# A photonic attention layer and a routed expert layer on one core: a chunk's rows, the last blank fills and the tail's value signs, weight loads, output and last rows put in another order

**Profiler page.** One profiled execution on the slowest core, in us unless ns is written; L12 is line 12 of the kernel. 1 busy time (PEld: TensorE's weight loads), 2 busy tenths in 40 slices (PEclk: granted clock), 3 DMA queues, 4 the chain that ended last, 5 costly groups with the idle time before them and its releaser, 6 DMA issues.

```text
span 538.6 us, 12133 instructions
## 1 busy us (share of the span) xinstructions
PE 431.7 (80%) x3688; PEld 351.5 (65%) x3689; DVE 364.0 (68%) x1008; ACT 269.1 (50%) x483; POOL 304.7 (57%) x364
## 2 busy tenths in 40 slices
PE   5493998899986995868425779999999999999930
PEld 2242835774674454757215669999999999997520
DVE  5968045887679687975961863888766666666742
ACT  5873265359544644022204457777666666563200
POOL 8820230023003047777777777777777775777874
PEclk9797579859976698565857899999999999999975
DMA  8239847958865119256997256777777777754132
GB/s 200 53 135 220 258 151 241 109 204 314 203 66 196 40 54 246 65 112 160 316 262 256 95 166 225 227 221 223 221 232 226 229 224 222 222 182 155 45 107 58
DMA packets 107996, 96.20 MB, mean 179 GB/s; under 512 B 34482, under 2 KB 82866, under 8 KB 107954
## 3 DMA queue, kind: packets, MB, share of 16 engines
q1 hardware_dynamic: 94290, 61.95, 44.0%
q0 software_dynamic: 12800, 33.57, 18.9%
q10 hardware_dynamic: 864, 0.14, 0.2%
HBM read 44.25 MB, written 51.38 MB: 178 GB/s over the span
## 4 chain that ended last, share of the span: by engine, by line
PE 51%; DVE 14%; POOL 12%; DMA 11%; issue 7%; ACT 3%; SPq 1%; DVEq 0%; POOLq 0%
PE bank L645 14%; POOL slot_rows L98 12%; PE bank L665 10%; PE bank L626 5%; PE bank L656 5%; PE bank L1757 4%; DMA kbd<-k_strips 3%; DMA vbd<-slot_rows,rows 2%; PE bank L1741 2%; DVE x L542 2%; PE bank L1742 2%; PE bank L1737 1%; PE bank L1745 1%; PE bank L1744 1%; DMA q_strips<-wall 1%
## 5 line engine op out<-in xcount | busy, mean ns | idle before, releaser
L98 POOL DMA_INDIRECT slot_rows<-xn,rows x128 | 130.8, 1022 | 64.1 <-issue 38.4
L426 POOL DMA_INDIRECT vbd<-slot_rows,rows x128 | 127.5, 996 | 42.7 <-issue 29.9
L645 PE MATMUL bank<-wall,amp 128*128 x512 | 89.3, 318 | 7.7 <-DVE sh_hid L511 4.2
L931 POOL DMA_DIRECT2D slot_rows<-pos x32 | 17.6, 561 | 117.7 <-ACT wall L1534 91.1
L645 PEld LDWEIGHTS bank<-wall,amp 128*128 128x128 f32 x512 | 78.2, 194 | 9.0 <-issue 8.8
L665 PE MATMUL bank<-wall,amp 88*128 x512 | 67.9, 275 | 0.5 <-DVE qs L517 0.5
L511 DVE TENSOR_TENSOR sh_hid<-ex,bank 128x176 f32<-128x176 f32 x128 | 42.2, 336 | 36.7 <-ACT ex L446 30.1
L665 PEld LDWEIGHTS bank<-wall,amp 88*128 88x128 f32 x512 | 62.6, 192 | 1.3 <-issue 1.2
L437 ACT ACTIVATE amp<-bank 128x512 f32<-128x512 f32 x64 | 38.1, 596 | 38.6 <-PE bank L626 38.6
L1757 PEld LDWEIGHTS bank<-qs,kbd 128*32 128x32 f32 x1024 | 47.1, 208 | 10.5 <-DMA kbd<-k_strips 7.6
L1757 PE MATMUL bank<-qs,kbd 128*32 128x16 f32 x1024 | 47.6, 250 | 7.8 <-DMA kbd<-k_strips 6.7
(11 more groups left out here) (273 smaller groups left out, 716.2 us busy)
## 6 DMA issues: line engine op xcount, KB each, us to landing
slot_rows<-pos POOLq DMA_DIRECT2D x32, 512.0 KB, 5.3
kbd<-slot_rows SPq DMA_DIRECT2D x64, 256.0 KB
slot_rows<-qs SPq DMA_DIRECT2D x64, 256.0 KB
wall<-in_wpack SPq DMA_DIRECT2D x22, 256.0 KB
q_strips<-wall SPq DMA_DIRECT2D x16, 256.0 KB, 3.2
qs<-q_strips SPq DMA_DIRECT2D x16, 256.0 KB
k_strips<-wall SPq DMA_DIRECT2D x8, 256.0 KB, 3.5
kbd<-k_strips SPq DMA_DIRECT2D x16, 128.0 KB, 6.7
```

The costliest lines, as they stand in the source:

```text
L98: g.indirect_dma_start(out=slots_d[m // 2][:, :], out_offset=at_k, in_=xn2[:, i, :], in_offset=None)\
L426: nc.gpsimd.indirect_dma_start(out=back[:, m % BACK, :], out_offset=None, in_=slots_d[q // 2][:, :], in_offset=at_k).then_inc(back_in[m % ...
L645: ins = t.matmul(bank[bk + n // 2][:, n % 2 * 2 * NI:(n % 2 + 1) * 2 * NI], slot_xT[:, r4 % 2, n * P:(n + 1) * P], up_cols[:, :, bass.ds(a ...
```

**Old kernel.**

| | us |
|---|---|
| median of 3 runs (537.82 to 540.37) | 539.09 |
| the profiled execution | 540.38 |
| its span, first to last instruction | 538.6 |

**Reference program.**

```python
# 2 x 1024 tokens of 128 values, all float32
def _forward(query, ...):                       # attention
    q, k, v = split(query @ W_qkv.T + b_qkv)    # 8 heads of 16
    qq, kq, vq = encode(q), encode(k), encode(v)        # normed, times a phase
    q_ent, k_ent = entangle(qq), entangle(kq)           # DEPTH = 3 steps along the heads
    coh = exp(1j * angle(sum(vq over heads)))           # a sign, per token and channel
    for c in range(4):                                  # circuits
        scores = abs(pattern(q_ent, k_ent)) ** 2 * SCALING
        w = sqrt(softmax(scores) + 1e-12) * cos(...)
        co = (w @ vq) * coh
        final += sup_w[c] * clip(abs(co), 1e-6, 1) * exp(1j * angle(co))
    return real(final) @ W_out.T + b_out

def _route(x):                                  # 8 experts of 64
    scores = sigmoid(x @ gate_w.T); choice = scores + gate_bias
    # the best 4 of 8 groups by their two best, then the best 8 experts
    return weights, normed, times 2.5
x = x + attention(layernorm(x))
h = layernorm(x)
x = x + sum over experts of rw * (silu(h @ Wg.T) * (h @ Wu.T)) @ Wd.T + shared(h)
```

**Modification.** Nothing is added to or taken from the work: instructions and DMAs are the same, their order and a few waits differ.

- POOL, last stage: the last five blank fills (27 to 31) no longer wait for chunk 3's first controls; they come behind `bias(3)` and wait for `r_ps` of chunk 1 (the end of `weigh(1)`), and `bias(3)` no longer stands behind them.
- DVE, last stage: `rows_of_slots(0)` stands right behind `slots(0)` instead of behind `entangle(3, 1)`; `sign_values(3)` moves from the tail into the last stage, ahead of `scores(1)`.
- DVE, tail: `residual(2)` and `moments(2)` go ahead of or right behind `pattern_less_max(3)`; the last two quarters of `amplitudes(3)` go behind `groups`.
- SP, tail: chunk 3's values go ahead of `measured(2)`; the waits between weight parts are gone, and ten pairs of up weights instead of six go ahead of `measured(3)`.
- PE, tail: `output(2)` goes ahead of `max_back(3)`, `tile_rows(0)` behind it; `transpose_xn2(2)` goes ahead of `sums_back(3)`; `transpose_xn2(3)` goes ahead of the first tile's turn, on ACT its copy too.

```diff
-BLANKED = (..., ((15, 21), (21, 27), (0, 0)), ((27, 32), (0, 0), (0, 0)))
+BLANKED = (..., ((15, 21), (21, 27), (0, 0)))
+LAST_BLANKS = (27, 32)
...
         @block.sync
-            measured(NCHUNK - 2)
             values_out(NCHUNK - 1)
             values_in(NCHUNK - 1)
+            measured(NCHUNK - 2)
...
-            sp.wait_ge(mb_ready, NCHUNK)
             for a in range(D_EARLY, NE, D_STEP):
                 down_weights(a, a + D_STEP)
-            for n, (step, count) in enumerate(((dm_ready, NCHUNK), (rz_ready, NCHUNK), (pr_ready, NCHUNK * 4),
-                                               (el_ready, NCHUNK - 1), (amp_ready, NCHUNK * 4 - 2),
-                                               (amp_ready, NCHUNK * 4))):
-                sp.wait_ge(step, count)
+            for n in range(10):
                 up_weights(n)
             measured(NCHUNK - 1)
-            up_weights(6)
-            up_weights(7)
-            for n, (step, count) in enumerate(((sel_ready, NCHUNK - 1), (place_ready, NCHUNK - 1), (x1_ready, NCHUNK))):
-                sp.wait_ge(step, count)
-                up_weights(8 + n)
+            up_weights(10)
...
         @block.gpsimd
+            for f in range(NCHUNK - 1):
+                stages(f)
+            bias(NCHUNK - 1)
+            pool.wait_ge(r_ps, 2 * (NCHUNK - 2))
+            for n in range(*LAST_BLANKS):
+                blank_slots(n)
...
         @block.vector
                 if w == 1:
-                    slots(0)
+                    places(0)
                 entangle(f, 1)
                 if w == 1:
-                    rows_of_slots(0)
                     controls(f, 2)
...
                 probabilities(b)
+                if f + 1 == NCHUNK:
+                    sign_values(f)
...
             owners(0)
-            sign_values(NCHUNK - 1)
             pattern_square(NCHUNK - 1)
             pattern_max(NCHUNK - 1)
+            residual(NCHUNK - 2)
             pattern_less_max(NCHUNK - 1)
+            moments(NCHUNK - 2, st2, mv2, rt2, var2)
             tile_columns(0)
-            residual(NCHUNK - 2)
-            moments(NCHUNK - 2, st2, mv2, rt2, var2)
             one_over_sum(NCHUNK - 1)
...
-            for k in range(4):
-                amplitudes(NCHUNK - 1, k)
+            amplitudes(NCHUNK - 1, 0)
+            amplitudes(NCHUNK - 1, 1)
             groups()
+            amplitudes(NCHUNK - 1, 2)
+            amplitudes(NCHUNK - 1, 3)
...
         @block.tensor
             pattern_max(NCHUNK - 1)
+            output(NCHUNK - 2)
+            max_back(NCHUNK - 1)
             tile_rows(0)
-            max_back(NCHUNK - 1)
-            output(NCHUNK - 2)
             sums(NCHUNK - 1)
+            transpose_xn2(NCHUNK - 2, bank[5])
             sums_back(NCHUNK - 1)
-            transpose_xn2(NCHUNK - 2, bank[5])
...
+            transpose_xn2(NCHUNK - 1, bank[4])
             slots_turned(0, 0)
-            transpose_xn2(NCHUNK - 1, bank[4])
             first_step()
```

More of the change, by code:

```diff
@@ L56 @@
 BLANKS = SLOTS * E // (P * TILES * NE)
-BLANKED = (((0, 3), (0, 0), (0, 0)), ((3, 9), (9, 15), (0, 0)), ((15, 21), (21, 27), (0, 0)), ((27, 32), (0, 0), (0, 0)))
+BLANKED = (((0, 3), (0, 0), (0, 0)), ((3, 9), (9, 15), (0, 0)), ((15, 21), (21, 27), (0, 0)))
+LAST_BLANKS = (27, 32)
 A_HALF, A_PREV, A_PHASE, A_PHASE2, A_CIRC = 0, 3, 6, 7, 8
@@ L993, in bias, with stages @@
                 g.tensor_tensor(xi, xi, bout[:, :].unsqueeze(1).to_broadcast([P, S, E]), ALU.add).then_inc(biased, 1)
[L995 to L1004, removed]
+            def stages(f):
+                for k in range(DEPTH):
+                    blanks(f, k)
+                bias(f)
+            for f in range(NCHUNK - 1):
[4 more added lines that the diff above has]
+                blank_slots(n)
             for m in range(NCHUNK):
@@ L1672, in _ @@
             first_tiles, second_tiles, other_tiles = tiles_scalar(act)
+            transposed(NCHUNK - 1, xn2T, bank[4], xn2T_ps, xn2T_ready)
             first_tiles()
-            transposed(NCHUNK - 1, xn2T, bank[4], xn2T_ps, xn2T_ready)
             second_tiles()
```

**Predicted.** PE's first tile at 286.17 was taken as the bound, reached by two arms; rows and scatters win 6.9, chunk 3's tail is ready about 279.5, so the start comes 6.7 earlier: 539.09 less 6.7 is 532.4 us, range 529.0 to 537.0.

**After the run.** Faster: a run takes 1.1% less time than it did.

The changed kernel takes **532.81 us** (median of 4 runs, 531.26 to 535.10) where the kernel before takes 539.73 beside it (4 runs, 537.82 to 540.94): a ratio of 0.989, 95% interval 0.985 to 0.993. The forecast was 532.4, in a range of 529.0 to 537.0. The profiled execution took 533.06, with a span of 531.3 (before: 540.38 and 538.6).

What follows compares the result with a forecast made beforehand.

Steps and rivals of the forecast that it cites:

- The add: DVE's add of `groups`, chunk 3's stage: 2.51 us falls to 0.77, 1.7 won, with POOL's bias add moved away.
- the rule on shared access: Skill's rule that DVE and GpSimd instructions reading SBUF exclude each other, PE never interfering: add gains 2.1, not 1.7.
- First scatter: POOL, chunk 0's first scatter: 8.4 us earlier, at 185.1 instead of 193.57, from earlier rows (6.7) and fills (1.7).
- Stage end: DVE, end of chunk 3's stage: 3.1 us earlier, 1.7 from the fills and 1.4 from the row block.
- POOL's new wait for chunk 1's rows: POOL ahead of chunk 1's scatters: waits 1.5 us for DVE's rows, leaving 6.9 of the 8.4 won.
- Landing and load "as before": Behind chunk 1's scatters: landing and slot load keep their length, so the first tile can be turned at 279.3.
- arm A: Rows, scatters of chunks 0 and 1, then load, leading to PE's first tile: 6.9 us earlier, at 279.3.
- Arm B: Chunk 3's softmax, `output(3)`, `normalise(3)`, leading to PE's first tile: last normed rows 2.9 us earlier, at 279.4.
- The three turns "have the same length in either order": PE at the tile start: turning normed rows ahead of the first tile costs no extra time.
- From the first tile to the end "in a fixed order": Tile part from PE's first tile on: runs in fixed order, so its 6.7 us earlier start is kept to the end.
- The weights: SP, tail: twenty up parts (22.2 us) and five down parts (7.6) from 228.7, through at 258.5, ahead of 266.1.
- the rival of weights backing up: SP, tail: weights at 1.6 times their time delay PE's start, 5.8 us slower, 544.9; chance 0.07 with anything else slower.

Runs made afterwards that it cites:

- r_after: The changed kernel measured a second time, nothing altered: 532.22 us, ratio 0.986 to the kernel before.
- p_rows: The kernel before with only chunk 0's row numbers moved right behind its slots: 538.55 us, ratio 0.999.
- p_tail: The kernel before with only the tail's new orders on SP, PE, ACT and DVE, value signs included: 535.89 us, ratio 0.994.
- q_fills: The changed kernel with the five last fills back behind chunk 3's first controls, the bias left early: 530.71 us (one run).

**Why the prediction was right.**

Distances are from G, for r_after, whose `entangle(3, 1)` began at half clock as in the kernel before; the changed kernel's first execution in brackets.

- **The add:** 2.50 to 0.74 (0.85), forecast 0.77. Right, and for its reason: the bias. The 2.1 of the rule on shared access did not come.
- **First scatter:** 8.6 earlier (8.4), forecast 8.4. Right.
- **Stage end:** L1133 3.9 earlier (5.2), forecast 3.1. The rest goes with the clock for the most part: the first two pairs of `entangle(3, 1)` took 2.05 and 1.84 in the kernel before, 2.05 and 1.18 in r_after, 1.10 and 1.02 in the first execution. The two levels show in one and the same kernel, so the difference between the last two is not the change's. Timeline of PE in r_after:

```profile
176.98 2.05 PE L1737 MATMUL bank<-wall 128*128 128x512 f32 x2
```

- **POOL's new wait for chunk 1's rows:** 1.12 in r_after, forecast 1.5. Right there; in the first execution it did not come, because chunk 0's scatters lasted until 227.73 and the rows were there at 226.42. Chunk 1's first scatter came 9.0 earlier (8.5), forecast 6.9. Timeline of POOL in r_after:

```profile
225.92 0.97 POOL L99 DMA_INDIRECT slot_rows<-xn,rows  x1 [1.12 <-DVE rows L1285]
```

- **Landing and load "as before":** wrong. The load came 10.4 earlier, of which 9.0 is the scatters and the rest a landing of 4.3 (3.3) instead of 5.7. And the step that took arm A for scatters, landing and load alone left out SP, whose weights would have held the loads. Since the change itself moves those weights, the whole came out right; of the parts alone it gave p_rows 4 to 5 (0.8 measured) and p_tail nothing (3.1 measured).
- **Arm B:** the last normed rows 5.0 earlier (6.6), forecast 2.9. The mechanism was right and the size off: the values went out 2.0 earlier (forecast 0.6), and landed in 2.0 instead of 5.1, 3.1 less (forecast 2.3). Together 2.2, what was missing. Chunk 3's mixed values did become later, by 2.2 (0.4), forecast 3.6.
- **Which arm:** PE starts 8.8 earlier, B's 3.8 of slack and its 5.0; A is some 1.6 ahead (an estimate: load at 270.35, and 3.3 as in the kernel before until its slots are there). The forecast had A 0.1 ahead of B and both at 6.7.
- **The three turns "have the same length in either order":** wrong by 0.9. With the normed rows first, PE waits 0.78 ahead of the second tile's turn.
- **From the first tile to the end "in a fixed order":** wrong by 1.6 (2.5), the tile part's start. The steps keep their order, not their length: products at half clock gave part of it back. From `gate_up(7)` on the length is the same, 216.1 (216.1), 215.9 before.
- **The sum:** 8.8 (10.3) at the first turn, less 0.9 for the turns and 1.6 (2.5) for the tile part's start, makes 6.3 (6.9). Forecast were 6.7, measured 6.9 by the medians, 6.0 by the ratio and 7.3 by that of r_after. The start came 2 to 4 earlier than forecast and about as much was lost behind it, so that the total meets this well is luck; that the change wins by an earlier start of the tiles, and not by one arm alone, is not.
- **The weights** were through at 253.9, forecast 258.5; the rival of weights backing up did not come. POOL's gather still waits 4.46 (forecast some 3), so POOL does not set the end.

**What to carry to other kernels.**

When a start waits for several arms, list them all, the issuing engine's own list among them: in p_rows SP, busy issuing weights, held the loads of slots that PE waited for, and moving the start of one arm alone by 6 to 7 us brought about 1. A gain ahead of a stretch of TensorE work is not kept in full if the engine enters it after a wait: 18 idle products in that wait were worth about 3 us here (0.981 against 0.986 and 0.989). An instruction on GpSimd that reads SBUF cost DVE 1.0 to 1.65 us here, so put it where DVE waits: the bias now stands at 141.06 to 142.33, most of it in a wait of DVE of 3.46.

**What was not expected of the hardware.**

- One kernel's profiled stages differ by chance of the execution: the start of `groups` lay between 156.80 and 161.85 over these fourteen traces (159.88 and 158.28 in the two of the changed kernel), and the same pair of products took 1.10 or 2.05 there. The Trainium skill (TensorE: Matmul & The Clock Gate, Part 1) says that the number of slow products differs from run to run of one kernel; the traces agree. Even counted from G, `gate_up(0)` lay 119.1 and 120.6 behind it in these two, so a difference of 1 to 2 us between two traces says little here, and ratios of several runs are needed.
- Behind thirteen idle products and a wait of 2.91 the granted clock was at its upper level for 1.4 us and then fell, although PE waited no more than 0.36, and q_fills shows the same products at the same lengths without the idle ones; behind thirty and a wait of 2.45 it stayed up for the tile turns and two gate products. What sets the difference is open.
